# Value projection placed inside the attention, key copies made by DMA, in a four-stage float32 model on one core

**Profile.** The page is one execution under the profiler, slowest core; times in us unless marked ns, Lnnn a source line. Parts: engine busy times, 40 slices in busy tenths (PEclk is TensorE's granted clock), DMA queues, the critical chain, the costliest instruction groups (busy, mean ns, idle before and its releaser), DMA issues.

```text
span 356.0 us, 8547 instructions
## 1 busy us (share of the span) xinstructions
PE 321.1 (90%) x2851; PEld 222.7 (63%) x2851; DVE 244.0 (69%) x1510; ACT 237.8 (67%) x455; POOL 185.7 (52%) x235
## 2 busy tenths in 40 slices
PE   3998888999999999869999859999999989799993
PEld 2775544666666666755778526666666767657782
DVE  5598865677777777488155867879888966762275
ACT  3323975787878787827553876998989994364722
POOL 8850008787878787403100048999998870442000
PEclk9999996999999999998999987999999999699997
DMA  7459946869787900000000000000000000000013
GB/s 206 109 146 187 226 88 161 193 165 195 169 189 169 191 1 2 3 2 0 0 2 1 0 2 1 3 4 2 1 2 3 2 4 2 0 2 0 0 32 88
DMA packets 46211, 22.68 MB, mean 64 GB/s; under 512 B 4900, under 2 KB 45784, under 8 KB 46168
## 3 DMA queue, kind: packets, MB, share of 16 engines
q1 hardware_dynamic: 45352, 21.55, 27.4%
q10 hardware_dynamic: 816, 0.59, 0.6%
HBM read 21.08 MB, written 1.05 MB: 62 GB/s over the span
## 4 chain that ended last, share of the span: by engine, by line
PE 65%; POOL 11%; ACT 11%; DVE 8%; issue 3%; DMA 1%; SPq 1%; DVEq 0%
PE P L586 13%; POOL WORK L383 8%; PE P L686 8%; PE P L696 8%; PE P L560 6%; PE P L611 6%; PE P L557 4%; ACT WORK L912 4%; PE P L573 3%; PE P L663 2%; ACT WORK L905 2%; DVE ST L1020 2%; PE P L516 2%; ACT KM L884 2%; PE P L675 1%
## 5 line engine op out<-in xcount | busy, mean ns | idle before, releaser
L383 POOL TENSOR_TENSOR WORK<-WORK,MX 128x1024 f32<-128x1024 f32 x64 | 120.2, 1900 | 91.0 <-DVE MX L1217 90.8
L912 ACT ACTIVATE WORK<-P 128x1024 f32<-128x1024 f32 x64 | 65.0, 1016 | 23.6 <-PE P L586 23.6
L1217 DVE CUSTOM_DVE_ANT_0 WORK<-P,FS 128x128 f32<-128x128 f32 x256 | 56.5, 287 | 26.1 <-PE P L560 26.1
L586 PEld LDWEIGHTS P<-CST,WORK 128*128 128x128 f32 x512 | 57.0, 144 | 27.5 <-issue 26.8
L586 PE MATMUL P<-CST,WORK 128*128 128x128 f32 x512 | 69.9, 281 | 3.9 <-ACT WORK L912 2.4
L905 ACT ACTIVATE WORK<-WORK 128x1024 f32<-128x1024 f32 x64 | 67.3, 1051 | 1.6 <-POOL WORK L383 1.6
L1217 DVE CUSTOM_DVE_ANT_0 WORK<-P,CST 128x128 f32<-128x128 f32 x256 | 56.5, 287 | 13.6 <-PE P L560 13.4
L1217 DVE DVE_READ_ACCUMULATOR2_ANT MX<- 128x1 f32 x512 | 42.8, 84 | 0.1
L560 PE MATMUL P<-KM,QF 32*128 32x512 f32 x256 | 38.7, 677 | 3.2 <-DVE MX L1217 3.2
L611 PE MATMUL P<-WORK,VP 128*32 128x128 f32 x1024 | 41.2, 279 | 0.0
L696 PE MATMUL P<-W,WORK 128*128 128x128 f32 x256 | 31.6, 276 | 0.0
(11 more groups left out here) (164 smaller groups left out, 474.9 us busy)
## 6 DMA issues: line engine op xcount, KB each, us to landing
FS<-in_fside_Bx16xSxS SPq DMA_DIRECT2D x64, 256.0 KB, 4.5
WORK<-in_x SPq DMA_DIRECT2D x4, 256.0 KB, 5.4
W<-in_L_cond_W SPq DMA_DIRECT2D x4, 256.0 KB, 3.1
out<-WORK SPq DMA_DIRECT2D x4, 256.0 KB, 2.3
CST<-in_consts ACTq DMA_DIRECT2D x1, 260.0 KB, 4.9
V<-in_mask_Bx1xSxS_bk SPq DMA_DIRECT2D x1, 256.0 KB, 6.6
CTX<-in_L_cond_B_grid ACTq DMA_DIRECT2D x1, 192.0 KB, 3.1
CTX<-in_L_cond_A_grid ACTq DMA_DIRECT2D x1, 128.0 KB, 4.1
```

The source lines that it names most:

```text
L383: pool.tensor_tensor(SE[:, c, :, :], SE[:, c, :, :], MX[:, c, :, None].to_broadcast([128, HU, S]), ALU.subtract).then_inc(a_sub, 1)
L586: ins = tr(P[:, 4 + hh // 4, S * (hh % 4):S * (hh % 4) + S], SE[:, v % 4, hh, :], ident)
L912: af(pT[:, v % 2, :, :].rearrange("p h k -> p (h k)"), P[:, 4:6, :].rearrange("p a k -> p (a k)"), ACT.Copy).then_inc(a_pT, 1)
L1217: ins = v.tensor_tensor_reduce(SE[:, c, hh, :], ps[:, j, :], bias, 1.0, -3.0e38, ALU.add, ALU.max, accum_out=MX[:, c, hh:hh + 1])
```

**Old kernel.**

| what | value |
|---|---|
| time, median of 3 (lowest to highest) | 356.16 us (354.72 to 359.02) |
| the profiled execution: time, span | 357.81 us, 356.0 us |
| PE (TensorE matmul) busy | 321.1 us, 90% of the span |
| DVE (VectorE) busy | 244.0 us, 69% |
| ACT (ScalarE) busy | 237.8 us, 67% |
| POOL (GpSimd) busy | 185.7 us, 52% |
| DMA queue q1 | 45352 packets, 21.55 MB |
| chain that ended last, by engine | PE 65%, POOL 11%, ACT 11%, DVE 8% |

**Task.**

```python
def _L1_cond_ref(src, src_mask, timestep, attention_bias, W_ada, ..., Wo, bo, ...):
    ...
    x = _ln(src) * (1.0 + scale) + shift
    q = (x @ Wq + bq).reshape(B, S, N_HEAD, HEAD_DIM).transpose(0, 2, 1, 3)
    k = (x @ Wk + bk).reshape(B, S, N_HEAD, HEAD_DIM).transpose(0, 2, 1, 3)
    v = (x @ Wv + bv).reshape(B, S, N_HEAD, HEAD_DIM).transpose(0, 2, 1, 3)
    scores = jnp.einsum('bhqd,bhkd->bhqk', q / math.sqrt(HEAD_DIM), k)
    scores = scores + attention_bias
    scores = jnp.where(src_mask, -jnp.inf, scores.astype(jnp.float32))
    probs = jax.nn.softmax(scores, axis=-1).astype(v.dtype)
    ctx = jnp.einsum('bhqk,bhkd->bhqd', probs, v)
    ctx = ctx.transpose(0, 2, 1, 3).reshape(B, S, D)
    x = x + (ctx @ Wo + bo)
    ...
# the second layer: the same, with a causal mask in place of the bias and the mask,
# and with its own weights; then the output stage, with two Gram-Schmidt bases of 32 columns
```

**Modification.** The value projection leaves the per-group loop. After the scores of sequence 0, TensorE makes v of three groups, and after those of sequence 1 of the fourth; ScalarE evacuates them, without a bias. The bias of v goes through Wo into the row that is added after the attention (one product and one addition at the start). ScalarE evacuates k once per group, into a plain buffer (kF); four DMAs per group, issued by SyncE, copy rows j, j + 4, j + 8, ... of it into copy j of KM, whose other rows are zeros that ScalarE writes at the start. The columns of Wq, Wk and their biases are permuted on the host so that each head's dimensions lie four rows apart. xT holds all four groups. SyncE's loads of the first layer's attention bias are interleaved with the key copies. The first transposes stand ahead of the second Gram-Schmidt products.

```diff
@@ -205,8 +200,9 @@
         fS = work(5120, NG, GW)
 
         xn = work(7168, 2, GB, D)
-        xT = work(1024, 2, GW)
-
+        xT = (work(4096, NG, GW), within(bias_flat, 4096, NG, GW))
+        kF = ([work(2560 + GW * g, GW) for g in range(NG - 1)] + [work(6656, GW)],
+              [within(bias_flat, 6144 + GW * g, GW) for g in range(NG)])
 
         SE = work(0, 4, HU, S)
         pT = work(4096, 2, HU, S)
...
@@ -308,12 +307,30 @@
             sp.dma_start(gsx[:, 1, :], a["L3_cond_V"]).then_inc(ld_gs, 16)
             sp.dma_start(LR[:, :], a["L3_cond_resp_w"]).then_inc(ld_gs, 16)
 
-            for u in range(NU):
+            def bias_in(u):
                 if u >= FSN:
                     sp.wait_ge(a_add, 2 * (u - FSN + 1))
                 for rows in (slice(0, 64), slice(64, 128)):
                     src = a["fside_Bx16xSxS_0"][u // 2, HU * (u % 2):HU * (u % 2) + HU, rows, :]
                     sp.dma_start(FS[rows, u % FSN, :, :], src.rearrange("h q k -> q h k")).then_inc(fs_landed[u % FSN], 16)
+
+            def keys_in(l, g):
+
+                sp.wait_ge(p_kf, NG * l + g + 1)
+                for j in range(HQ):
+                    sp.dma_start(KM[j:128:HQ, GB * g:GB * g + GB, j, :],
+                                 kF[l][g][j:128:HQ, :].rearrange("p (b t) -> p b t", b=GB)).then_inc(km_landed[g], 16)
+
+            for u in range(4):
+                bias_in(u)
+            sp.wait_ge(km_zero, 2)
+            for g in range(NG):
+                keys_in(0, g)
+                bias_in(4 + g)
+            for u in range(FSN, NU):
+                bias_in(u)
+            for g in range(NG):
+                keys_in(1, g)
...
@@ -507,13 +522,25 @@
                 pe.wait_ge(p_xT, n)
                 if g >= 2:
                     pe.wait_ge(p_qf, n - 2)
-                    pe.wait_ge(p_km, n - 2)
+                    pe.wait_ge(p_kf, n - 2)
                 elif l:
                     pe.wait_ge(m_g, NF * NG)
                 elif g == 1:
                     pe.wait_ge(s_stage, NG)
...
@@ -521,24 +548,30 @@
                     pe.wait_ge(s_fTp, 3 * NG)
                     pe.wait_ge(s_U, NG)
                     turn_normed(0, 0)
+                    pe.wait_ge(su_dve, 3)
+                    for m in range(2):
+                        ins = mm(P[:, 7, 128 * m:128 * m + 128], COL[:, V_BV + m:V_BV + m + 1].to_broadcast([128, 128]), WO[:, m, :],
+                                 start=True, stop=True)
+                    ins.then_inc(su_pe, 1)
                 for g in range(NG):
-                    n, par = NG * l + g + 1, g % 2
                     q_and_k(l, g)
                     if g + 1 < NG and (l == 0 or g):
                         turn_normed(l, g + 1)
                     if l == 0:
-                        for j in range(GB):
-                            ins = tr(P[:, par, D * j:D * j + D], xT[:, par, D * j:D * j + D], ident)
-                        ins.then_inc(p_back, 1)
-                    if g >= 2:
-                        pe.wait_ge(p_v, n - 2)
-                    elif l:
-                        pe.wait_ge(m_t, NG - 1 + g)
-                    elif g == 0:
-                        pe.wait_ge(su_act, 5)
-                    for j in range(GB):
-                        ins = mm(P[:, 6 + par, D * j:D * j + D], xT[:, par, D * j:D * j + D], WV[:, l, :], start=True, stop=True)
-                    ins.then_inc(p_q, 1)
+                        turn_back(g)
+
+            def values(l, g):
+
+                if g == 0:
+                    pe.wait_ge(*((m_t, NG) if l else (p_nat, NG)))
+                elif g == 1:
+                    pe.wait_ge(p_qf, NG * (l + 1))
+                    pe.wait_ge(p_kf, NG * (l + 1))
+                elif g == 3:
+                    pe.wait_ge(p_v, NG * l + 1)
+                for j in range(GB):
+                    ins = mm(P[:, (7, 4, 5, 7)[g], D * j:D * j + D], xT[l][:, g, D * j:D * j + D], WV[:, l, :], start=True, stop=True)
+                ins.then_inc(p_vm, 1)
 
             def attention(l):
 
...
@@ -618,10 +650,19 @@
                     if b >= 2:
                         transposes(2 * b - 3)
                         pv(2 * b - 4)
-                    gs_dots(b)
+                    if b == 0:
+                        gs_dots(0)
+                        for g in range(NG - 1):
+                            values(l, g)
+                    elif b == 1:
+                        values(l, NG - 1)
+                        transposes(0)
+                        gs_dots(1)
+                    else:
+                        gs_dots(b)
                     if b >= 3:
                         back(b - 3)
-                    if b >= 1:
+                    if b >= 2:
                         transposes(2 * b - 2)
                     if b >= 2:
                         pv(2 * b - 3)
...
@@ -820,6 +861,10 @@
 
             act.wait_ge(su_pe, 1)
             af(GRT[:, :, :], P[:, 5, 0:384].rearrange("p (m d) -> p m d", m=3), ACT.Copy).then_inc(su_act, 1)
+
+            km_flat = KM[:, :, :, :].rearrange("p b j t -> p (b j t)")
+            for h in range(2):
+                af(km_flat[:, 4096 * h:4096 * h + 4096], ident[:, 0:1].to_broadcast([128, 4096]), ACT.Copy, scale=0.0).then_inc(km_zero, 1)
 
             def relu(g):
                 act.wait_ge(s_stage, g + 1)
...
+                    act.wait_ge(p_q, 2 * n)
+                    at = V_BQK + 2 * l + 1
+                    af(kF[l][g], P[:, 3 + 2 * par, :], ACT.Identity, bias=COL[:, at:at + 1]).then_inc(p_kf, 1)
 
                 if l:
                     act.preload_act_table_set("natural_log_exp_and_others")
@@ -873,17 +922,25 @@
                 if l == 0:
                     relu(3)
                     rstd_of(2, 1)
+                else:
+                    evac(1)
                 for g in range(NG):
-                    n, par = NG * l + g + 1, g % 2
-                    if l and g == 0:
-                        evac(1)
+                    keys(g)
                     if g + 1 < NG and (l == 0 or g):
                         evac(g + 1)
-                    act.wait_ge(p_q, 3 * (n - 1) + 2)
-                    for j in range(HQ):
-                        ins = af(KM[:, GB * g:GB * g + GB, j, :], P[:, 3 + 2 * par, :].rearrange("p (b t) -> p b t", b=GB), ACT.Identity,
-                                 bias=BKM[:, l, j:j + 1], scale=CST[:, C_HM + j:C_HM + j + 1])
-                    ins.then_inc(p_km, 1)
+
+            def values(l, g):
+
+                act.wait_ge(p_vm, NG * l + g + 1)
+                if l:
+                    act.wait_ge(a_pv, NU)
+                else:
+                    act.wait_ge(mask_set, 2)
+                for h2 in range(2):
+                    dst = VP[:, GB * g:GB * g + GB, :, :].rearrange("p b (r h2) (w e) -> p b r h2 w e", h2=2, w=2)[:, :, :, h2, h2, 0:DH]
+                    src = P[:, (7, 4, 5, 7)[g], :].rearrange("p (b r h2 e) -> p b r h2 e", b=GB, h2=2, e=DH)[:, :, :, h2, :]
+                    ins = af(dst, src, ACT.Copy)
+                ins.then_inc(p_v, 1)
 
             def attention(l):
                 base = NU * l
@@ -911,15 +968,21 @@
                         act.wait_ge(a_pv, u - 1)
                     af(pT[:, v % 2, :, :].rearrange("p h k -> p (h k)"), P[:, 4:6, :].rearrange("p a k -> p (a k)"), ACT.Copy).then_inc(a_pT, 1)
 
+                for g in range(NG - 1):
+                    values(l, g)
                 for b in range(B):
                     if b >= 1:
                         exps(2 * b - 2)
+                    if b == 1:
+                        values(l, NG - 1)
                     if b >= 2:
                         evac(2 * b - 3)
                     if b >= 1:
                         exps(2 * b - 1)
+                    if b == 1:
+                        evac(0)
                     gs_norm_of(GS * l + b)
-                    if b >= 1:
+                    if b >= 2:
                         evac(2 * b - 2)
 
                 exps(NU - 2)
...
@@ -1149,50 +1210,35 @@
                 def natural(g):
 
                     dve.wait_ge(p_back, g + 1)
-                    v.tensor_tensor(X[:, GB * g:GB * g + GB, :], four(P[:, g % 2, :]), BOB[:, 0:1, :].to_broadcast([128, GB, D]), ALU.add).then_inc(p_nat, 1)
+                    v.tensor_tensor(X[:, GB * g:GB * g + GB, :], four(P[:, 6 + g % 2, :]), BOB[:, 0:1, :].to_broadcast([128, GB, D]), ALU.add).then_inc(p_nat, 1)
 
                 def queries(g):
...
+                    dve.wait_ge(bo_sum, 1)
                     natural(0)
-                    values(0)
                     queries(1)
                     later_norm(3)
                     natural(1)
-                    values(1)
...
@@ -1205,6 +1251,9 @@
                 def biased(w, half):
 
                     u, c = base + w, w % 4
+                    if half == 0 and w in (2, 3):
+                        for g in range(NG):
```

(71 more changed lines are left out.)

5 lines of the change are left out of this document (removed).

**Predicted.** The prediction took ScalarE to bound the first layer's projection, about 4.2 us a group. Its terms, -2.2 (first attention's start), -2 (second layer), -1 (attention starts) and +0.7 (zeroing), summed to -4.5 us: 351.6 us, range 348.0 to 355.0.

**After the run.**

| | before | after |
|---|---|---|
| median of 18 executions (lowest to highest) | 357.70 us (354.64 to 360.81) | 354.33 us (353.27 to 358.67) |
| profiled execution: time, span | 357.81, 356.0 us | 354.31, 352.5 us |
| busy: PE, DVE, ACT | 321.1, 244.0, 237.8 us | 315.5, 238.6, 232.7 us |
| DMA queue q1 | 45352 packets, 21.55 MB | 49676 packets, 23.52 MB |

A forecast was written before the change was run, and what follows sets the result against it.

The forecast's parts named there:

- A first-layer period falls from about 4.2 us to 3.5 or 3.6 us, three periods save about 1.9 us: First layer's projection: ScalarE's limit of about 4.2 us a group gives way to a serial chain of 3.5 to 3.6 us.
- q and k products 1.24 us (two of 618 ns): First layer's projection: TensorE's share of the predicted serial chain, beside key evacuation 0.7, turned tokens 1.4 and hand-overs 0.2 us.
- the ScalarE limit of 4.2 us: First layer's projection before the change: per group, 2.85 us of masked key copies and 1.41 us of turned tokens on ScalarE.
- The first attention begins 2 to 2.5 us earlier: First layer: three shorter periods save about 1.9 us and the last v product, 0.89 us, leaves, less some unplaced waiting.
- The second layer gives 2 us: Second layer's projection: two v products of 0.89 us leave the chain among the last two groups; 2 us taken off.
- v's products cost nothing in the starts, the transposes' new order gives 1 us in all: Both attentions' starts: v fills TensorE's softmax wait; first transposes skip waiting for Gram-Schmidt products, 1.03 us; 1 us counted in all.
- The zeroing takes 8 to 9 us and costs 0.5 to 1 us: Program start: zeroing 8192 columns on ScalarE nearly fills 6.91 us idle before the sine, may delay first layer's statistics.
- The copies by DMA stay hidden: Key copies in the attentions: DMA has several microseconds before the second sequence needs them, so they should cost nothing.
- The strongest way to end slower: Both layers: small-packet key copies land late, scores wait, zeroing delays the start; about 360 us; slower by over 2% 0.04.

**Why the prediction saw the direction and made the gain too large.**

The main cause of the measured gain is v's products in the starts of the two attentions. TensorE waits there for the first softmax; before the change its granted clock fell to 0.50 (1.2 GHz) at 57 to 61 us and 214 to 218 us, and with v's products in these waits it stayed at 1.00 (2.4 GHz). With 12 of the 16 products of each layer left out of the changed kernel it took 358.67 us instead of 354.33 us: the clock stood at 0.50 from 210 to 222 us of that run, and the third sequence's score products took 2.09 us instead of 1.14 us. Useless products in the same place of the kernel before kept the clock at 1.00 and took 1.65 us off the first attention's start and 1.09 us off the second attention in the profiled execution; in the timed median, 356.36 us against 357.83 us, they gave part of the gain, within an interval that does not exclude none. With ScalarE's key copies restored and all else changed the kernel took 355.34 us, 2.5 us under the kernel before: the move of v carries most of the gain. The clock shows over all executions: the median of the mean granted clocks was 0.961 in the kernel before, 0.956 with most of v's products left out of the changed kernel, 0.976 with the useless products and 0.977 in the changed kernel. The Trainium skill says the same of the engine, in "TensorE: Matmul & The Clock Gate", section "What's actually happening": the throttled clock is the default and activity lifts it. The trace agrees (0.50 after the waits, 1.00 where products fill them), with one exception: with most of v's products left out the clock held at 1.00 in the first layer of the profiled execution.

The prediction was 351.6 us, 1.3% under the 356.16 us it started from; the measured ratio is 0.9929, 0.7%, with 354.33 us inside the range of 348.0 to 355.0. Point by point:

- "A first-layer period falls from about 4.2 us to 3.5 or 3.6 us, three periods save about 1.9 us": wrong, it was 4.16 us after. The term that was mis-sized is "q and k products 1.24 us (two of 618 ns)". The row of that group says x16 and 7.9 us of busy time for four groups, which is four instructions and 2.0 us a group: a float32 product stands in the trace as two. With 2.00, 0.69 and 1.40 us and the hand-overs the chain gives 4.16 us. Hence the ScalarE limit of 4.2 us and this chain behind it were of one size, and taking 2 us of copies from ScalarE exposed the other. Masked copies put back gave 4.07 us; turning the next group ahead of the products brought the attention 2.2 us nearer to the first normalization (17.32 us instead of 19.49 us).
- "The first attention begins 2 to 2.5 us earlier": it began 0.87 us earlier in the profiled pair, but 0.70 us of that was there at the first normalization, ahead of the projection. From the normalization to the attention it was 19.49 us instead of 19.66 us, so the projection gave 0.17 us. One group of v's products, 0.89 us, did leave its end. But the first group's key evacuation (0.58 us) now stands ahead of the second group's turned tokens, and a period did not get shorter.
- "The second layer gives 2 us": the piece ahead of its attention gave 0.79 us. The term took the v products for the whole difference. Two groups of v's products left the chain, but the last key evacuation and the writing of xT took their place between the q and k products (0.69 and 0.68 us, at 200.78 and 201.47 us of the chain).
- "v's products cost nothing in the starts, the transposes' new order gives 1 us in all": the first half was right and far too small. The first attention's start gave 1.84 us and the second attention 0.75 us in the profiled pair, and not through the order: alone in the kernel before it took 357.69 us against 358.15 us (ratio 1.0021, 0.9982 to 1.0060), and undone in the changed kernel 354.54 us. The step that is missing is the clock: the prediction saw idle time to be filled and did not ask at which clock TensorE worked after it.
- "The zeroing takes 8 to 9 us and costs 0.5 to 1 us": it took 7.11 us, moved the sine by 0.33 us, and the first normalization did not come later (28.60 us after, 29.30 us before; 29.13 us with the zeroing left out and ScalarE's masked copies restored). It cost nothing that shows.
- "The copies by DMA stay hidden": right in the changed kernel, where VectorE's waits in the first attention's start were for TensorE alone. It holds by little: with the next group turned ahead of the products, and so the attention started at 45.32 us instead of 48.09 us, VectorE waited 3.61 us for them. The strongest way to end slower, copies that land late, did not come about in the changed kernel. What the DMA copies bring over ScalarE's is 1.0 us by the medians, not clear of noise; in the profiled executions they brought 0.77 us in the second projection and nothing in the first.

So two terms that were too large (2.2 and 2 us, against 0.17 and 0.79 us) were partly made up by one that was not seen: that 354.33 us lies inside the range is in part luck. In the first start the gain is the clock: at 1.00 it took 16.32 us with all of v's products and 16.33 us with a quarter of them, at 0.50 it took 18.16 us before the change and 17.71 us with only the order changed. Open remains how much of the second attention's 0.75 us is the clock, since its fall differs between executions, and the pieces at the entries of the feed-forwards and at the end: 1.20 us lost in the first (clock 0.66 instead of 0.83 over 155 to 165 us), 0.95 us won in the second, 0.5 us lost behind it. No run isolated these, and they nearly cancel.

**What to carry to other kernels.**

Work that one engine must do anyway is best put where that engine waits while a pipeline fills: on TensorE it can also keep the clock up for what comes after the wait, and here the two attentions together became 2.6 us shorter although they had taken in all of v's products. Before crediting the relief of a busy engine, add up the serial chain through the other engine from instruction counts per group, not from the mean of one; two limits of 4.1 and 4.2 us look like one. And when a start moves earlier, ask what the queue of DMA issues can follow.

**What the runs showed of the hardware.**

- Executions of one program differ in time as they differ in TensorE's clock: the kernel before took a median of 359.76 us at a mean granted clock of 0.951 and 354.94 us at 0.970. Taking 24 of v's products out of the changed kernel made it 4.3 us slower.
- The granted clock of the record does not show the pace of the first microseconds: it reads 1.00 from 5 to 15 us in the kernel before, while a stencil product took 0.43 us until 13.97 us and 0.22 us from there on.
- A float32 product is two instructions in these traces: four products of 128x128 are x8, 0.89 us, and two of 128x512 are x4, 2.0 us.
- A DMA of 64 KB between two SBUF tiles, in pieces of 512 bytes, took 0.6 us of its queue to issue; those out of the first layer's buffer landed after a median of 3.1 us, while loads of the attention bias ran, and those of the second after 2.0 us.
- ScalarE filled 4096 columns from SBUF in 3.6 us, 0.45 us per 512, less than the 0.7 us of a 512-column copy out of PSUM.
